# Second attention of a two-layer sequence kernel: output projection per head in two held PSUM banks, one bank for transposes, probabilities scaled on ScalarE

## The chip, the cores and the metric

The kernel runs on the 8 cores of one Trainium2 chip. Cores 0 to 3 carry the first sequence, cores 4 to 7 the second; every core computes the whole sequence up to the last layers and keeps one block of 128 tokens of the result. The metric is the device time of the slowest core in microseconds (us). Engines are named as the profile names them: PE (TensorE matmuls), PEld (its weight loads), DVE (VectorE), ACT (ScalarE), POOL (GpSimd), SP (SyncE, which issues the DMAs).

## The reference, cut to what matters

Two layers: an attention with 16 heads of width 16, then an attention with 16 heads of width 128 and a mixture of experts (layer 0); then a state-space block and a second mixture of experts (layer 1). The change lies in the second attention, which gets the normalized tokens `h` (512 tokens of width 256 on each core):

```python
q = (h @ wq + bq).reshape(b, s, H, HD).transpose(0, 2, 1, 3)   # H = 16, HD = 128; k, v alike
q = q * cos + _rotate_half(q) * sin                            # k alike
scores = jnp.einsum('bhqd,bhkd->bhqk', q, k) / math.sqrt(HD)
scores = jnp.where(causal[None, None], scores, jnp.finfo(jnp.float32).min)
probs = jax.nn.softmax(scores.astype(jnp.float32), axis=-1).astype(q.dtype)
out = jnp.einsum('bhqk,bhkd->bhqd', probs, v)
out = out.transpose(0, 2, 1, 3).reshape(b, s, H * HD)
return out @ wo + bo
```

The result is added to the tokens and normalized.

## The kernel before, in words

The program is a row of blocks with a barrier between them; the second attention is one block, with an instruction list written by hand for each engine and semaphores between them. It works in 64 steps, `s = 4h + i`: head `h` (0 to 15) and query block `i` (0 to 3, 128 queries each). Step `s` scores the queries of block `i` against the `128(i+1)` keys before them, so the widths are 128, 256, 384 and 512.

One step's data goes this way. PE `scores(s)` writes one of two banks `sc` (three split-precision matmuls and a mask matmul); DVE takes the row maximum `b_nmax` (L867); ACT takes the exponential into `b_pr` and the row sum with it (L800); one step later DVE inverts the sum (L872) and multiplies the probabilities by it in place (L875). PE `turn(s)` transposes them into one of two banks `tp`, three steps behind (`LAG`); ACT copies them to `b_prT` (L807). At the last step of a head PE `weigh(h-1)` multiplies the previous head's transposed probabilities by its values into bank `ob`, and ACT `out_head` adds the bias and stores the head's result in `b_attT` (L778), which has room for all 16 heads.

Ahead of the steps, for later heads: PE `project(h+2, c)` makes queries (c=0) and keys (c=1) of head h+2, DVE `rotate` applies the rotary embedding in three pieces for each (L846, L850), POOL adds the pieces (L901), ACT rounds the sum to the high part (L785) and POOL takes the low part (L909). `values` makes the values of two heads in two halves. ACT `split_qk`, `split_v` and their POOL halves split the weights that SP loads into high and low parts. Three banks `xb` are shared by projections and values in a rota of two heads (`xb_of`, `xb_of_values`), so the work that stands beside a step differs between even and odd heads (`ahead`, `ROTATE`).

The output projection takes one matmul of 256 columns for each head and block of tokens, 64 in all, and needs a bank for each of the four token blocks. The three `xb` banks and one `sc` bank become free for that only near the end: from step 57 on, `out_project_early` puts four such matmuls into each step for heads 0 to 12 and blocks 0 to 2 (39 of them); the other 25 follow the last `weigh`. DVE then adds each token block to the tokens (L884) and normalizes it.

Of the kernel before, what the change touches and what calls it, by code (L numbers as in the profile page):

```python
# [64 lines left out]
def build_program(nc, a, out):  # L65
    top = ExitStack()
    with top:
# [503 lines left out]
        with lay:  # L571
# [8 lines left out]
            attT = sb("b_attT", [P, B_H, S], ctx=lay)  # L580
# [3 lines left out]
            sc, tp, ob, xb = bank[0:2], bank[2:4], bank[4], bank[5:8]  # L584

            op = (xb[2], xb[1], xb[0], sc[0])
            EARLY, PER_STEP = B_H - 3, 4

            def xb_of(h, c):

                return xb[c + 1 - h % 2]

            def xb_of_values(i, c):
                return xb[2 * (1 - c)] if i else sc[c]

            with nc.Block() as blk:
                @blk.sync
                def _(sp):
# [5 lines left out]
                    for h in range(2, B_H):  # L604
# [10 lines left out]
                        if h == 4:  # L615
                            sp.dma_start(wo[:, :, :], a["b_wo"].rearrange("(h p) n -> p h n", p=P)).then_inc(sem("b_wo"), 16)

                @blk.tensor
                def _(pe):
                    def wait_bank(h, c):  # L620

                        if h % 2 == 1 and c == 0 and h > 3:
                            pe.wait_ge(sem("b_val"), h - 1)
                        elif h % 2 == 0 and c == 1 and h > 2:
# [4 lines left out]
                    def project(h, c):  # L629
                        pe.wait_ge(sem("b_wqk_lo"), h + 1)  # L630
                        wait_bank(h, c)
                        x = xb_of(h, c)
# [36 lines left out]
                    def turn(s):  # L669
                        pe.wait_ge(sem("b_pr"), s + 1)  # L670
                        if s >= 2:
                            pe.wait_ge(sem("b_prT"), s - 1)
                        for j in range(s % NT + 1):
                            ins = pe.transpose(tp[s % 2][:, j * P:(j + 1) * P], pr[s % (LAG + 1)][:, j * P:(j + 1) * P],  # L674
                                               ident[:, :])
# [12 lines left out]
                    def ahead(h, i):  # L688

                        if h % 2 == 1:  # L690
                            if i < 2 and h + 2 < B_H:
                                project(h + 2, i)
                            if i == 3 and h + 1 < B_H:
                                values((h + 1) // 2, 0)
                        else:
                            if i == 0 and h:
                                values(h // 2, 1)
                            if i in (1, 3) and h + 2 < B_H:
                                project(h + 2, i // 2)

                    def out_project(t, heads):

                        for h in heads:
                            ins = pe.matmul(op[t][:, 0:D], attT[:, h, t * P:(t + 1) * P], wo[:, h, :],  # L704
                                            start=(h == 0), stop=(h == B_H - 1))
                        return ins

                    def out_project_early(n):

                        for k in range(n * PER_STEP, min((n + 1) * PER_STEP, 3 * EARLY)):  # L710
                            t, h = k // EARLY, k % EARLY
                            if k == 0:
                                pe.wait_ge(sem("b_wo"), 16)
                                pe.wait_ge(sem("b_out"), EARLY)
                            if h == 0:

                                if t == 1:
                                    pe.wait_ge(sem("b_parts"), 6 * B_H)
                                else:
                                    pe.wait_ge(sem("b_val"), B_H - 1 + t // 2)  # L720
                            out_project(t, (h,))

# [7 lines left out]
                    FIRST = NT * (B_H - 2)  # L730
# [10 lines left out]
                    for n in range(LAG):  # L741
                        turn(B_STEPS - LAG + n)
                        out_project_early(B_STEPS - FIRST - 1 + n)
                    weigh(B_H - 1)


                    pe.wait_ge(sem("b_exp"), B_STEPS)
                    out_project(NT - 1, range(4))
                    pe.wait_ge(sem("b_out"), B_H)
                    for t in range(NT - 1):  # L750
                        out_project(t, range(EARLY, B_H)).then_inc(sem("b_oproj"), 1)
                    out_project(NT - 1, range(4, B_H)).then_inc(sem("b_oproj"), 1)
                    pe.wait_ge(sem("b_h"), NT)
# [3 lines left out]
                def _(act):  # L757
# [35 lines left out]
                    for s in range(B_STEPS + LAG):  # L793
# [18 lines left out]
                        if i == 0 and h >= 2:  # L812
                            out_head(h - 2)
# [1015 lines left out]
```

## Time and profile before

| | |
|---|---|
| three runs | 534.76, 537.63 and 557.3 us; median 537.63 us |
| profiled execution, its own time | 535.34 us |
| its span, slowest core (core 0) | 533.4 us; the eight cores 521.5 to 533.4 us |
| busy over the span | PE 431.8 us (81%), DVE 354.8 (67%), ACT 283.1 (53%), POOL 209.8 in 172 instructions (39%) |
| second attention on core 0 | from 114.66 us (first projection) to 328.99 us (last variance) |
| granted TensorE clock, core 0 | 0.906 on the mean of the span |

The span runs from the first to the last instruction of the slowest core; the time of an execution is 1.9 us longer. PE's busy time counts matmuls from issue to a modelled end, and they overlap; how long a piece of PE work holds the engine is read from the start of one matmul to the start of the next.

### The profile page before, as it was taken

To read this page: it belongs to the slowest core of one execution; us is meant where nothing else is said; L and a number is where in the kernel's file an instruction comes from. 1 tells how busy PE (TensorE), PEld (TensorE's weight loads), DVE (VectorE), ACT (ScalarE), POOL (GpSimd) and SP (SyncE) were. 2 spreads that over 40 slices of the span, in tenths; PEclk is the share of its full clock that TensorE was granted. 3 is DMA by queue.
4 is the path that set the end of the run, shared out by engine and by line. 5 is a ranking of instruction groups with operands and counts; after the bars stand their busy time and mean duration, and the time that the engine had idled before them with its cause. 6 is when DMAs were issued, how large, how long until landed. Compare 5 with 4: busy or idle time off the path is not lost. (4 is left out here: it accounts for less than half of the span.)

```text
span 533.4 us, 7747 instructions; the slowest of 8 cores (521.5 to 533.4 us)
## 1 busy us (share of the span) xinstructions
PE 431.8 (81%) x2544; PEld 317.9 (60%) x2544; DVE 354.8 (67%) x793; ACT 283.1 (53%) x690; POOL 209.8 (39%) x172
## 2 busy tenths in 40 slices
PE   3999998758889989889898997996575377776596
PEld 1565665636677767677677885785423365553354
DVE  0566566466969889898895305677466788886421
ACT  1657658213555666656655421323237799997221
POOL 1000000308676667765773001225000879896000
PEclk9989889978989999999998998589588589999599
DMA  7700000021431111021000000400495000000000
GB/s 188 209 2 2 1 2 1 1 59 62 116 103 60 32 49 41 21 79 41 1 1 2 1 1 0 159 0 2 108 300 202 0 2 0 2 1 0 1 0 11
DMA packets 16028, 24.81 MB, mean 47 GB/s; under 512 B 4431, under 2 KB 8531, under 8 KB 15732
## 3 DMA queue, kind: packets, MB, share of 16 engines
q1 hardware_dynamic: 15988, 24.32, 15.1%
q8 instruction: 21, 0.34, 0.3%
q14 instruction: 19, 0.16, 0.1%
HBM read 24.18 MB, written 0.13 MB: 46 GB/s over the span
## 5 line engine op out<-in xcount | busy, mean ns | idle before, releaser
L800 ACT ACTIVATE b_pr<-psum,b_nmax 128x128 f32<-128x128 f32 (+1 forms) x64 | 33.7, 527 | 55.8 <-DVE b_nmax L867 55.6
L901 POOL TENSOR_TENSOR b_qk<-b_part 128x512 f32<-128x512 f32 x32 | 43.2, 1354 | 40.1 <-DVE b_part L850 40.0
L1332 PEld LDWEIGHTS psum<-c_diag,c_duT 128*128 128x128 f32 x256 | 32.3, 204 | 31.0 <-ACT c_diag L1414 24.8
L1332 PE MATMUL psum<-c_diag,c_duT 128*128 128x128 f32 x256 | 35.2, 293 | 19.0 <-ACT c_diag L1414 13.6
L867 DVE TENSOR_REDUCE b_nmax<-psum 128x1 f32<-128x128 f32 (+1 forms) x64 | 31.3, 490 | 27.7 <-PE psum L666 26.5
L850 DVE SCALAR_TENSOR_TENSOR b_part<-psum,b_bqk,b_rope 64x512 f32<-64x512 f32 x64 | 48.0, 750 | 2.1
L875 DVE TENSOR_SCALAR b_pr<-b_pr,b_rsum 128x128 f32<-128x128 f32 (+1 forms) x64 | 47.7, 746 | 2.3
L909 POOL TENSOR_TENSOR b_qk_l<-b_qk,b_qk_h 128x512 fp32r<-128x512 f32 x32 | 41.1, 1297 | 15.4 <-ACT b_qk_h L785 11.8
L1588 POOL TENSOR_TENSOR c_dbu<-c_du,c_bs 128x512 f32<-128x512 f32 x32 | 40.3, 1279 | 7.1 <-ACT c_bs L1406 6.4
L635 PE MATMUL psum<-xh,b_wqk_h 128*128 128x512 f32 x64 | 29.0, 453 | 15.9 <-DVE b_part L850 11.4
L518 DVE TENSOR_REDUCE a_nmax<-psum 128x2 f32<-128x256 f32 (+3 forms) x32 | 26.3, 822 | 21.4 <-PE psum L345 21.0
L558 POOL TENSOR_TENSOR b_wqk_l<-b_wqk,b_wqk_h 128x512 fp32r<-128x512 f32 x2 | 2.5, 1264 | 96.3 <-ACT b_wqk_h L469 96.3
L458 ACT ACTIVATE a_pr<-psum,a_nmax 128x128 f32<-128x128 f32 (+3 forms) x64 | 33.1, 524 | 5.9 <-DVE a_nmax L518 5.4
L704 PE MATMUL psum<-b_wo,b_attT 128*128 128x256 f32 x128 | 30.7, 390 | 2.2 <-ACT b_attT L778 2.2
L354 PE MATMUL psum<-ident,a_pr 128*128 128x128 f32 x160 | 26.3, 299 | 4.6 <-DVE a_prT L525 4.5
L674 PE MATMUL psum<-ident,b_pr 128*128 128x128 f32 x160 | 28.6, 277 | 0.0
L663 PE MATMUL psum<-b_qk_h 128*128 128x128 f32 (+1 forms) x64 | 26.0, 407 | 2.9 <-POOL b_qk_l L909 2.9
L846 DVE SCALAR_TENSOR_TENSOR b_part<-psum,b_bqk,b_rope 128x512 f32<-128x512 f32 x32 | 23.8, 743 | 5.3 <-PE psum L637 5.0
L704 PEld LDWEIGHTS psum<-b_wo,b_attT 128*128 128x128 f32 x128 | 24.0, 195 | 5.2 <-issue 2.3
L637 PE MATMUL psum<-xl,b_wqk_h 128*128 128x512 f32 x64 | 26.4, 412 | 0.0
L636 PE MATMUL psum<-xh,b_wqk_l 128*128 128x512 f32 x64 | 26.3, 410 | 0.0
L155 POOL TENSOR_TENSOR rstd<-var_eps,power 128x2 f32<-128x2 f32 (+1 forms) x4 | 2.6, 651 | 59.8 <-DVE var_eps L120 59.8
(265 smaller groups left out, 1244.8 us busy)
## 6 DMA issues: line engine op xcount, KB each, us to landing
b_wqk<-in_b_wqk SPq DMA_DIRECT2D x16, 256.0 KB, 3.0
d_up<-in_d_wup SPq DMA_DIRECT2D x8, 512.0 KB, 11.6
b_wv<-in_b_wv SPq DMA_DIRECT2D x8, 256.0 KB, 2.7
b_wo<-in_b_wo SPq DMA_DIRECT2D x1, 2048.0 KB, 11.4
d_dn<-in_d_wdn SPq DMA_DIRECT2D x8, 256.0 KB, 11.7
a_wqkv<-in_a_wqkv SPq DMA_DIRECT2D x4, 384.0 KB, 6.6
b_rope<-in_b_rope SPq DMA_DIRECT2D x1, 1024.0 KB, 8.7
m_up<-in_m_wup SPq DMA_DIRECT2D x4, 256.0 KB, 3.2
```

What stands on the lines that cost most here:

```text
L458: act.activation(pr[s % 6][:, 0:w], sc_of(u, n)[:, 0:w], ACT.Exp, bias=nmax[:, s:s + 1], scale=1.0, accum_out=ssum[:, s:s + 1]).then_inc(s ...
L635: pe.matmul(x[:, :], wh, xh[:, kt, :], start=(kt == 0), stop=False)
L674: ins = pe.transpose(tp[s % 2][:, j * P:(j + 1) * P], pr[s % (LAG + 1)][:, j * P:(j + 1) * P], ident[:, :])
L704: ins = pe.matmul(op[t][:, 0:D], attT[:, h, t * P:(t + 1) * P], wo[:, h, :], start=(h == 0), stop=(h == B_H - 1))
L800: act.activation(pr[s % (LAG + 1)][:, 0:w], sc[s % 2][:, 0:w], ACT.Exp, bias=nmax[:, s:s + 1], scale=1.0, accum_out=ssum[:, s:s + 1]).then ...
L850: ins = v.scalar_tensor_tensor(out=t[lo:lo + half_p, 1, :], in0=xb_of(h, c)[hi:hi + half_p, :], scalar=bqk[lo:lo + half_p, c, 1, h:h + 1], ...
L867: v.tensor_reduce(nmax[:, s:s + 1], sc[s % 2][:, 0:w], AX.X, ALU.max, negate=True).then_inc(sem("b_max"), 1)
L875: v.tensor_scalar(p, p, rsum[:, s - 1:s], None, ALU.mult).then_inc(sem("b_pr"), 1)
L901: pool.tensor_tensor(qk[c][:, :], part[c][:, 0, :], part[c][:, 1, :], ALU.add).then_inc(sem("b_qk"), 1)
L909: pool.tensor_tensor(qk_l[h % 2][c][:, :], qk[c][:, :], qk_h[h % 2][c][:, :].bitcast(F32), ALU.subtract).then_inc(sem("b_qk_lo"), 1)
L1332: ins = pe.matmul(TURNED[r % 3][:, j * P:(j + 1) * P], duT[k][:, j * P:(j + 1) * P], diag[n % 2][:, j, :], start=True, stop=True)
L1588: pool.tensor_tensor(dbu[r % 4][:, :], du[:, m, :], bs[n % 2][:, :], ALU.mult).then_inc(sem("c_dbu"), 1)
```

## The change

- **Banks.** `xb` shrinks from three banks to two, `tp` from two to one, and two banks `acc` hold the output of all four token blocks (two blocks in each) through the whole stage. Two matmuls with a zero matrix open them at the start of the block, after a POOL memset; all projections then add to them.
- **Output projection.** `out_project(h-2, t)` runs inside head h: token blocks 0 and 1 at i=0, block 2 at i=1, block 3 at i=2. It waits for `out_head(h-2)` at i=0. What is left after the last step are heads 14 and 15. `b_attT` becomes three buffers, and wo (2 MB) is loaded two heads earlier in SP's list.
- **Scaling.** The multiplication by the inverse row sum moves from DVE to ACT (`ACT.Copy` with a scale for each partition), right behind the next step's exponential. DVE keeps the reciprocal.
- **Order.** `project(h+2, i)` stands at i=0 and 1 in every head, half of `values` at i=2; `weigh(h-1)` is issued ahead of `turn(s-3)`; `turn(s)` waits for the copy of step s-1 in place of s-2. DVE's rotary pieces have one order for all heads. On POOL the add and the weight splits change places. On ACT `out_head` moves ahead of the copy, behind the scaling.

```diff
-            attT = sb("b_attT", [P, B_H, S], ctx=lay)
+            attT = [sb(f"b_attT{i}", [P, S], ctx=lay) for i in range(3)]
...
-            sc, tp, ob, xb = bank[0:2], bank[2:4], bank[4], bank[5:8]
...
+            sc, tp, ob, xb, acc = bank[0:2], bank[2], bank[3], bank[4:6], bank[6:8]
...
-                        if h == 4:
+                        if h == 2:
                             sp.dma_start(wo[:, :, :], a["b_wo"].rearrange("(h p) n -> p h n", p=P)).then_inc(sem("b_wo"), 16)
...
+                    def project(h, c):
+                        pe.wait_ge(sem("b_wqk_lo"), h + 1)
+                        if c == 0 and h >= 4:
                             pe.wait_ge(sem("b_val"), h - 1)
                         elif h:
-                            pe.wait_ge(sem("b_parts"), 6 * (h - 1) + 3 * (2 - h % 2))
...
+                            pe.wait_ge(sem("b_parts"), 6 * (h - 1) + 3 * (c + 1))
...
-                            pe.wait_ge(sem("b_parts"), 12 * i + 6 + 3 * c)
+                            during = 2 * i - 1 + c
+                            if during + 2 < B_H:
+                                pe.wait_ge(sem("b_parts"), 6 * (during + 2) + 3)
...
                         pe.wait_ge(sem("b_pr"), s + 1)
-                        if s >= 2:
-                            pe.wait_ge(sem("b_prT"), s - 1)
+                        if s:
+                            pe.wait_ge(sem("b_prT"), s)
...
+                    def out_project(h, t):
+                        if t == 0:
+                            pe.wait_ge(sem("b_out"), h + 1)
+                        if t == 0 and h == 0:
+                            pe.wait_ge(sem("b_wo"), 16)
+                        pe.matmul(total(t), attT[h % 3][:, t * P:(t + 1) * P], wo[:, h, :],
+                                  start=False, stop=(h == B_H - 1 and t % 2 == 1)).then_inc(sem("b_oproj"), 1)
+
+                    pe.wait_ge(sem("b_none"), 1)
+                    for n in range(2):
+
+                        pe.matmul(acc[n][:, :], none_bf[:, :], ident_bf[:, :].unsqueeze(1).to_broadcast([P, NT, P]),
+                                  start=True, stop=False)
...
                         scores(s)
-                        ahead(h, i)
-                        if s > FIRST:
-                            out_project_early(s - FIRST - 1)
+                        if i < 2 and h + 2 < B_H:
+                            project(h + 2, i)
+                        if i == 2 and 0 < h < B_H - 1:
+                            values((h + 1) // 2, 1 - h % 2)
+                        if i == NT - 1 and h:
+                            weigh(h - 1)
                         if s >= LAG:
                             turn(s - LAG)
-                        if i == NT - 1 and h:
-                            weigh(h - 1)
...
+                        if h >= 2 and i < 3:
+                            for t in ((0, 1), (2,), (3,))[i]:
+                                out_project(h - 2, t)
...
+                        if 1 <= s <= B_STEPS:
+                            w = ((s - 1) % NT + 1) * P
+                            p = pr[(s - 1) % (LAG + 1)][:, 0:w]
+                            act.wait_ge(sem("b_rsum"), s)
+                            act.activation(p, p, ACT.Copy, scale=rsum[:, s - 1:s]).then_inc(sem("b_pr"), 1)
+                        if i == 0 and h >= 2:
+                            out_head(h - 2)
...
-                            p = pr[(s - 1) % (LAG + 1)][:, 0:w]
-                            v.tensor_scalar(p, p, rsum[:, s - 1:s], None, ALU.mult).then_inc(sem("b_pr"), 1)
...
+                        if h + 2 < B_H:
+                            add_up(h + 2, 0)
+                        if h % 2 == 0 and h < B_H - 2:
+                            split_v(h // 2 + 1)
                         if h + 3 < B_H:
                             split_qk(h + 3)
                         if h + 2 < B_H:
...
+                            add_up(h + 2, 1)
```

Three places where the lists change. The first is PE at i=0 of an odd head in the middle of the stage: the end of `project(h+2, 0)`, `turn` of two blocks, and the next step's scores. Before:

```order
L635 MATMUL psum<-xh,b_wqk_h1 128x512
L636 MATMUL psum<-xh,b_wqk_l1 128x512
L637 MATMUL psum<-xl,b_wqk_h1 128x512
L674 MATMUL psum<-ident,b_pr1 128x128 x2
L663 MATMUL psum<-b_qk_h11,b_qk_h10 128x256
L664 MATMUL psum<-b_qk_l11,b_qk_h10 128x256
L665 MATMUL psum<-b_qk_h11,b_qk_l10 128x256
```

and in the changed kernel:

```order
L627 MATMUL psum<-xh,b_wqk_h1 128x512
L628 MATMUL psum<-xh,b_wqk_l1 128x512
L629 MATMUL psum<-xl,b_wqk_h1 128x512
L670 MATMUL psum<-ident,b_pr1 128x128 x2
L689 MATMUL psum<-b_wo,b_attT0 128x256 x2
L659 MATMUL psum<-b_qk_h11,b_qk_h10 128x256
L660 MATMUL psum<-b_qk_l11,b_qk_h10 128x256
L661 MATMUL psum<-b_qk_h11,b_qk_l10 128x256
```

Two output projections now stand between the transposes and the next scores, and PE keeps its order, so the scores wait for whatever they wait for.

The second is ACT around the change from an even to an odd head: the exponential of the last block (512 wide) and of the first block of the next head (128 wide), with what stands behind each. Before:

```order
L800 ACTIVATE b_pr3,b_ssum<-psum,b_nmax 128x512
L807 ACTIVATE b_prT<-psum 128x128
L766 ACTIVATE b_wv_h<-b_wv 128x512
L800 ACTIVATE b_pr0,b_ssum<-psum,b_nmax 128x128
L807 ACTIVATE b_prT<-psum 128x2x128
L778 ACTIVATE b_attT<-psum,b_bv 128x512
```

and in the changed kernel:

```order
L774 ACTIVATE b_pr3,b_ssum<-psum,b_nmax 128x512
L780 ACTIVATE b_pr2<-b_pr2,b_rsum 128x384
L788 ACTIVATE b_prT<-psum 128x128
L774 ACTIVATE b_pr0,b_ssum<-psum,b_nmax 128x128
L780 ACTIVATE b_pr3<-b_pr3,b_rsum 128x512
L752 ACTIVATE b_attT0<-psum,b_bv 128x512
L788 ACTIVATE b_prT<-psum 128x2x128
```

A scaling (L780) follows every exponential, and the head's result (L752) stands behind the exponential of its step and the 512-wide scaling.

The third is PE behind the last step: transposes of the last two blocks, the last `weigh`, and what is left of the output projection. Before:

```order
L674 MATMUL psum<-ident,b_pr2 128x128 x3
L704 MATMUL psum<-b_wo,b_attT 128x256 x4
L674 MATMUL psum<-ident,b_pr3 128x128 x4
L704 MATMUL psum<-b_wo,b_attT 128x256 x3
L684 MATMUL psum<-scratch,b_val1 128x512
L684 MATMUL psum<-scratch,b_val1 128x384
L684 MATMUL psum<-scratch,b_val1 128x256
L684 MATMUL psum<-scratch,b_val1 128x128
L704 MATMUL psum<-b_wo,b_attT 128x256 x25
```

and in the changed kernel:

```order
L670 MATMUL psum<-ident,b_pr2 128x128 x3
L689 MATMUL psum<-b_wo,b_attT2 128x256 x4
L670 MATMUL psum<-ident,b_pr3 128x128 x4
L680 MATMUL psum<-scratch,b_val1 128x512
L680 MATMUL psum<-scratch,b_val1 128x384
L680 MATMUL psum<-scratch,b_val1 128x256
L680 MATMUL psum<-scratch,b_val1 128x128
L689 MATMUL psum<-b_wo,b_attT0 128x256 x4
```

The 25 projections at the end have become 4.

## Rows read from the trace of the kernel before

**Rows 1.** Busy time of each engine in three stretches of the stage, core 0.
```profile
core 0: us, PE busy (x) PEld busy (x) DVE busy (x) ACT busy (x) POOL busy (x), PEclk, DMA share, GB/s
149.50:283.00 133.50, 123.02 (x712) 97.44 (x710) 118.57 (x217) 81.68 (x213) 89.41 (x70) 0.99 0.12 35
283.00:308.70 25.70, 23.85 (x114) 19.05 (x115) 10.16 (x25) 11.90 (x31) 5.08 (x4) 0.93 0.01 2
308.70:329.00 20.30, 18.95 (x92) 15.85 (x90) 4.47 (x15) 2.73 (x5) 0.71 (x1) 1.00 0.00 0
```

**Rows 2.** DVE's scaling in 149.5 to 283 us: by line, then by shape.
```profile
L875 DVE TENSOR_SCALAR b_pr<-b_pr,b_rsum 128x512 f32<-128x512 f32 (+3 forms) x48 | 38.1, 794 | 1.7
...
L875 DVE TENSOR_SCALAR b_pr<-b_pr,b_rsum 128x256 f32<-128x256 f32 x12 | 16.0, 1333 | 0.4
...
L875 DVE TENSOR_SCALAR b_pr<-b_pr,b_rsum 128x384 f32<-128x384 f32 x12 | 5.6, 464 | 0.4
```

**Rows 3.** Waits in the same stretch: us in total, times, longest.
```profile
PE psum L635 <- DVE b_part L850: 8.4, 5, 1.7
```

**Rows 4.** PE's order of time in heads 8 and 9: start us, us, instruction.
```profile
203.78 0.31 PE L663 MATMUL psum<-b_qk_h 128*128 128x128 f32 x1
...
204.19 0.48 PE L635 MATMUL psum<-xh,b_wqk_h 128*128 128x512 f32 x1
...
205.68 0.38 PE L674 MATMUL psum<-ident,b_pr 128*128 128x128 f32 x2
...
209.89 0.36 PE L648 MATMUL psum<-b_wv_h,xh 128*128 128x256 f32 x1
...
211.36 0.27 PE L674 MATMUL psum<-ident,b_pr 128*128 128x128 f32 x1
...
223.54 0.27 PE L674 MATMUL psum<-ident,b_pr 128*128 128x128 f32 x1
223.65 2.32 PE L684 MATMUL psum<-scratch,b_val 128*128 128x512 f32 x8
225.72 0.31 PE L663 MATMUL psum<-b_qk_h 128*128 128x128 f32 x1
```

**Rows 5.** ACT in 149.5 to 283 us by line: busy, mean ns of one.
```profile
L785 ACT ACTIVATE b_qk_h<-b_qk 128x512 fp32r<-128x512 f32 x24 | 14.4, 626 | 0.0
...
L778 ACT ACTIVATE b_attT<-psum,b_bv 128x512 f32<-128x512 f32 x12 | 8.3, 690 | 0.0
```

**Rows 6.** From scores to exponential in head 15, i=0, in order of time.
```profile
296.17 0.31 PE L663 MATMUL psum<-b_qk_h 128*128 128x128 f32 x1
...
297.14 0.37 ACT L800 ACTIVATE b_pr<-psum,b_nmax 128x128 f32<-128x128 f32 x1 [2.56 <-DVE b_nmax L867]
```

**Rows 7.** PE at the start of the stage and in heads 1 and 2, in order of time.
```profile
116.08 0.63 PE L635 MATMUL psum<-xh,b_wqk_h 128*128 128x512 f32 x1
...
117.36 0.63 PE L635 MATMUL psum<-xh,b_wqk_h 128*128 128x512 f32 x1
...
136.96 0.47 PE L635 MATMUL psum<-xh,b_wqk_h 128*128 128x512 f32 x1 [1.77 <-DVE b_part L850]
...
148.52 0.33 PE L663 MATMUL psum<-b_qk_h 128*128 128x128 f32 x1 [1.87 <-POOL b_qk_l L909]
```

**Rows 8.** The last two heads and the end of the stage, in order of time.
```profile
282.95 0.37 ACT L800 ACTIVATE b_pr<-psum,b_nmax 128x128 f32<-128x128 f32 x1 [1.66 <-DVE b_nmax L867]
...
308.80 0.38 PE L674 MATMUL psum<-ident,b_pr 128*128 128x128 f32 x2
...
314.54 2.32 PE L684 MATMUL psum<-scratch,b_val 128*128 128x512 f32 x8
316.69 10.96 PE L704 MATMUL psum<-b_wo,b_attT 128*128 128x256 f32 x50
...
327.69 0.42 DVE L884 TENSOR_TENSOR pre<-psum,pre 128x256 f32<-128x256 f32 x1 [4.08 <-PE psum L704]
...
328.82 0.17 DVE L120 TENSOR_SCALAR var_eps<-mv 128x2 f32<-128x2 f32 x1
```

More of the change, by code:

```diff
@@ L686, in weigh @@
                         ins.then_inc(sem("b_weighed"), 1)
[L688 to L721, printed above, removed]
+                    def out_project(h, t):
[9 more added lines that the diff above has]
+                                  start=True, stop=False)
                     pe.wait_ge(sem("x_lo"), 2)
@@ L733, in _ @@
                         scores(s)
-                        ahead(h, i)
-                        if s > FIRST:
-                            out_project_early(s - FIRST - 1)
+                        if i < 2 and h + 2 < B_H:
[4 more added lines that the diff above has]
+                            weigh(h - 1)
                         if s >= LAG:
                             turn(s - LAG)
-                        if i == NT - 1 and h:
-                            weigh(h - 1)
-                    for n in range(LAG):
-                        turn(B_STEPS - LAG + n)
-                        out_project_early(B_STEPS - FIRST - 1 + n)
-                    weigh(B_H - 1)
[L747 to L753, printed above, removed]
+                        if h >= 2 and i < 3:
+                            for t in ((0, 1), (2,), (3,))[i]:
+                                out_project(h - 2, t)
+                    turn(B_STEPS - 3)
+                    turn(B_STEPS - 2)
+                    for t in range(NT):
+                        out_project(B_H - 2, t)
+                    turn(B_STEPS - 1)
+                    weigh(B_H - 1)
+                    for t in range(NT):
+                        out_project(B_H - 1, t)
                     transpose_tokens(pe, nrm, sem("b_nrm"), sem("b_turn2"))
@@ L777, in out_head @@
                         act.wait_ge(sem("b_weighed"), h + 1)
-                        act.activation(attT[:, h, :], ob[:, :], ACT.Identity, bias=bv[:, h:h + 1]).then_inc(sem("b_out"), 1)
+                        if h >= 3:
+                            act.wait_ge(sem("b_oproj"), NT * (h - 2))
+                        act.activation(attT[h % 3][:, :], ob[:, :], ACT.Identity, bias=bv[:, h:h + 1]).then_inc(sem("b_out"), 1)
                     def split_head(h, c):
@@ L853, in rotate @@
                             ins.then_inc(sem("b_parts"), 1)
[L856 to L857 removed]
+                    ROTATE = ((0, 0),), ((0, 1), (0, 2)), ((1, 0), (1, 1)), ((1, 2),)
                     v.wait_ge(sem("b_small"), 64)
@@ L893, in _, with add_up, split_head @@
                 def _(pool):
[L894 to L910 removed]
+                    def add_up(h, c):
+                        pool.wait_ge(sem("b_parts"), 6 * h + 3 * (c + 1))
+                        if h:
+                            pool.wait_ge(sem("b_qk_hi"), 2 * (h - 1) + c + 1)
+                            pool.wait_ge(sem("b_qk_lo"), 2 * (h - 1) + c + 1)
+                        pool.tensor_tensor(qk[c][:, :], part[c][:, 0, :], part[c][:, 1, :],
+                                           ALU.add).then_inc(sem("b_qk"), 1)
+                    def split_head(h, c):
+                        pool.wait_ge(sem("b_qk_hi"), 2 * h + c + 1)
+                        if h >= 2:
+                            pool.wait_ge(sem("b_scores"), NT * (h - 1))
+                        pool.tensor_tensor(qk_l[h % 2][c][:, :], qk[c][:, :], qk_h[h % 2][c][:, :].bitcast(F32),
+                                           ALU.subtract).then_inc(sem("b_qk_lo"), 1)
                     def split_qk(h):
@@ L922, in split_v @@
                                            ALU.subtract).then_inc(sem("b_wv_lo"), 1)
-                    add_up(0)
-                    split_heads(0)
+                    pool.memset(none_bf[:, :], 0.0).then_inc(sem("b_none"), 1)
+                    for c in range(2):
+                        add_up(0, c)
+                    for c in range(2):
+                        split_head(0, c)
                     split_qk(2)
-                    add_up(1)
+                    for c in range(2):
+                        add_up(1, c)
                     for h in range(B_H):
                         if h + 1 < B_H:
-                            split_heads(h + 1)
+                            split_head(h + 1, 0)
+                            split_head(h + 1, 1)
+                        if h + 2 < B_H:
+                            add_up(h + 2, 0)
+                        if h % 2 == 0 and h < B_H - 2:
+                            split_v(h // 2 + 1)
                         if h + 3 < B_H:
```

77 lines of the change are left out of this document (20 added, 57 removed).

## The prediction

> **What bounds the kernel now.** I read the busy time by stretches first, to see which engine is near full where the change acts. From 149.5 to 283 us, heads 2 to 13, DVE is busy 118.57 of 133.5 us and PE 123.02, ACT only 81.68 [rows 1]; PE's figure overlaps itself, so its real load needs starts. Next the order of time of PE over heads 8 and 9, which shows what one head of PE work holds. From the first scores of head 8 to its last transpose lie 7.58 us without a gap over 0.3 (203.78 to 211.36), the transpose of one block holds 0.11 (223.54 to 223.65) and an unhindered `weigh` 2.07 (223.65 to 225.72) [rows 4]: 9.76 us for a head. Two heads took 225.72 - 203.78 = 21.94 us, 10.97 each, so PE waits 1.2 us a head. The waits name the largest part: projections wait for DVE's rotary pieces to free a bank, 5 times for 8.4 us [rows 3]. DVE is late because of the scaling: 48 in this stretch take 38.1 us, 794 ns each, and the 256-wide one 1,333 ns where the wider 384 takes 464 [rows 2]. So the loop is paced by DVE with PE close behind. Last I read the end of the stage. From 283 to 329 us DVE is nearly idle and PE full [rows 1]: here the output projection is the bound, down to 50 records in 10.96 us behind the last `weigh` [rows 8].
>
> **The change part by part.** A matmul of the output projection leaves two records, so 50 records are 25 matmuls, 0.438 us each [rows 8], 1.75 us for a head's four. All 64 cost 28 us of PE before and after; the change moves them from where PE is full into the loop, where PE had 1.2 us a head to spare.
>
> *Scaling.* It takes 3.2 us a head from DVE (38.1/12) [rows 2]; what stays is (118.57 - 38.1)/12 = 6.7 us. That is far under PE's 9.76, so the waits of rows 3 go, and PE is the next to be late: the relief is worth at most the 1.2 us a head.
>
> Row and rule: the 256-wide scaling takes 1,333 ns against 464 for a wider one [rows 2], while POOL works 89.41 of 133.5 us [rows 1]. The Trainium skill, SBUF — State Buffer, section Who interferes with whom, says that such a VectorE operation takes a port pair shared with GpSimd, and that whichever is second blocks for the whole instruction; the rows agree. By that rule the move would free DVE of more than the arithmetic; the sum here is limited by PE either way.
>
> On ACT no row shows the scaling itself. Bounds at 512 columns: 0.49 us would be as cheap as anything DVE did, and I take no less; a 512-wide copy from SBUF takes 0.626 and one with a pointer for each partition 0.690 [rows 5]; the dear end is DVE's disturbed 1.33 [rows 2]. I take 0.6, nearest to the copies. Over a head four scalings add about 1.9 us to ACT's 6.8 (81.68/12) [rows 1], 8.7 in all, with PE at 11.5: ACT does not become the bound by load.
>
> The row on ACT, 626 ns for 512 columns [rows 5], is dearer than DVE's undisturbed 464 for 384 [rows 2]. The Trainium skill, ScalarE: Activation LUTs, section Rules for kernel authors, says to put multiplications on VectorE and not on ScalarE. By that rule the move loses; here the trace says that DVE's price is the disturbed one, 794 ns on the mean, so by the row ScalarE is not dearer.
>
> *Start.* Before the first projection come a POOL memset and two zeroing matmuls of 512 columns. At the clock of that place three matmuls take 117.36 - 116.08 = 1.28 us, 0.43 each [rows 7]: 0.86, and for the memset and its hand-over between nothing and the 1.2 us of a mean POOL instruction. I take +1.0. The load of wo moves ahead of the weights of head 3; I take nothing for that, and up to 2 us if these come late.
>
> *Heads 0 and 1.* PE waits 1.77 us for rotary pieces and 1.87 us at the first scores of head 2, for POOL [rows 7]. The second goes: DVE's pieces for head 2 are done within head 0 in the new order, so POOL has them early. The first stays in another form: on POOL the weight split for head 3 now stands behind an add and the split of the values' weights, two POOL instructions or some 2.4 us later. I take -2.0, between 0 and -3.6.
>
> *Heads 2 to 13.* PE's work becomes 9.76 + 1.75 = 11.51 us a head. At i=0 a new wait comes: the output projection needs `out_head(h-2)`, which ACT runs behind this step's exponential and the 512-wide scaling. From the start of the scores to the exponential 0.97 us [rows 6], exponential and sum about 0.4, scaling 0.6, `out_head` 0.69 [rows 5], hand-over 0.1: 2.75. PE gets there after scores and projection, 205.68 - 203.78 = 1.90 [rows 4], and two transposes, 0.2: it waits 0.65. Behind it on PE stand the next scores, and DVE and ACT wait for those. I followed the other waits through a head. The single transpose bank: each copy ends 1 to 3 us ahead of the next `turn`, since a projection, `values` or `weigh` lies between. `weigh(h-1)`: the copy it needs is ready 0.5 us ahead. `values`: its bank is free 0.5 us ahead. Even heads let POOL's weight split end 0.7 us late for the next projection, inside that wait. So 11.51 + 0.65 = 12.2 us. Unnamed waits I add from before: 12 heads from 148.52 [rows 7] to 282.95 - 0.97 = 281.98 [rows 8, 6] took 133.5 us; less 12 x 9.76 and the 8.4 named there remain 8.0, 0.66 a head. The rows do not split it further; part of it is queueing on DVE, which the change removes, so I take 0.2, with 0 and 0.66 as ends. 12 x 12.4 = 148.8 against 133.5: **+15.3 us**.
>
> *Heads 14 and 15.* Before, 308.80 - 281.98 = 26.8 us [rows 8]. After, no projection (two of 205.68 - 204.19 = 1.49 [rows 4]): 9.76 - 2.98 + 1.75 = 8.5 in head 14 and without `values` (211.36 - 209.89 = 1.47 [rows 4]) 7.1 in head 15. The wait at i=0 grows to 2.75 - 0.41 - 0.2 = 2.1 in each, as no projection covers it, and late copies add 0.6: 20.4. **-6.4 us**.
>
> *End.* Before, from the last `weigh` (314.54) to the last variance (328.82 + 0.17) 14.45 us [rows 8]. After: `weigh` 2.1, the way over `out_head` 1.0, two output projections 0.9, the way to DVE 0.2, then four blocks on DVE at 328.99 - 327.69 = 1.3 each [rows 8], 5.2, since the blocks come faster than DVE takes them: 9.4. The stretch from 308.80 to 314.54 loses 14 of its 22 records but gains waits of each transpose for the copy before it; I take -0.3. **-5.3 us**.
>
> Sum: +1.0 - 2.0 + 15.3 - 6.4 - 5.3 = +2.6. On the profiled execution's own 535.34 us that is 537.9; the profiled time lies 2.3 us under the median of the three runs, 537.63, whose fastest is 534.76. I forecast **538 us**, no change that can be told: this kernel's measurement resolves about 2%, here 10.7 us.
>
> **The rivals.**
>
> *PE runs without waits.* If the head's result reaches PE in time (ACT's exponential and scaling overlap more than I take) and no unnamed wait is left, a head is 11.51: 12 x 0.9 = 10.7 us less, 527. For it: PE is full in the last 20 us without a gap [rows 1]. Against: the chain of 2.75 us has its rows. Still within 2%. For over 2% faster, heads 0 and 1 would have to give 3.6 as well and the start nothing: 524.
>
> *ScalarE's queue sets the head (slower).* Place: `out_head` at i=0 and the copy ahead of `weigh` at i=3, both now behind a scaling. Price: if a 512-wide scaling takes 1.33 us, the dear end, the wait at i=0 is 1.4 in place of 0.65, and the copy for `weigh`, with 0.5 in hand, is late by about 0.2: 0.9 a head, 12 x 0.9 = 10.8, 549. It decides from a scaling of about 1.2 us, or from hand-overs that add as much; 546 is 2% slower. For: PE now asks ACT for something in every step with a bank fewer. Against: SBUF copies on ACT take 0.63 every time [rows 5].
>
> *The end does not shrink.* If heads 14 and 15 are held by the chain scores, maximum, exponential, scaling, transpose, copy, and the last blocks come to DVE late, half of the 11.5 us stays: 544.
>
> *DVE's relief paces the loop.* That needs PE to have room; with 11.51 us of PE work in a head it has none, so I give it no chance of its own beyond the first rival.
>
> **How the numbers follow.** The forecast, 534 to 543 by its own ends, 0.55; PE without waits 0.17, of it 0.05 beyond 2%; ScalarE's queue 0.18, of it 0.15 beyond 2%; the end that does not shrink 0.10, of it 0.03 beyond. Faster 0.05, same 0.77, slower 0.18. For 8 in 10 the range leaves out the outer half of the first rival and the upper third of the slow ones: 529 to 547.
>
> **What would show it.** Right: scalings on ACT of 0.4 to 0.7 us; DVE busy near 6.7 us a head; heads 2 to 13 at 12.0 to 12.7 us each; PE waiting for `b_attT` by some 0.7 us at each i=0; no wait of projections for rotary pieces in the loop; the last `weigh` followed by 8 records in place of 50, and about 10 us from it to the last variance. Wrong: heads of 11.5 us or of 13 and more, scalings over 1 us, or PE waiting elsewhere, above all `turn` for the copies or a projection for POOL's weight split.

## The result and the profile after

Changed kernel 539.09 us median, kernel before 534.88 us on the same chip: ratio 1.0076, interval 1.0063 to 1.0089. No change by the 2% bound, with a small loss that 20 runs of each resolve. The profiled execution took 538.74 us (before 535.34).

To see where 3.4 us went I cut the second attention at the same points as in the prediction: first projection, exponentials that open heads 0, 2 and 14, last variance. These are the rows cut at in the kernel after, core 0, in order of time, with the last `weigh` and the matmuls behind it:
```profile
128.94 0.37 ACT L774 ACTIVATE b_pr<-psum,b_nmax 128x128 f32<-128x128 f32 x1 [2.55 <-DVE b_nmax L841]
...
150.58 0.37 ACT L774 ACTIVATE b_pr<-psum,b_nmax 128x128 f32<-128x128 f32 x1 [0.41 <-DVE b_nmax L841]
...
296.76 0.37 ACT L774 ACTIVATE b_pr<-psum,b_nmax 128x128 f32<-128x128 f32 x1 [0.41 <-DVE b_nmax L841]
...
323.78 2.42 PE L680 MATMUL psum<-scratch,b_val 128*128 128x512 f32 x8 [0.69 <-ACT scratch L788]
...
326.98 1.99 PE L689 MATMUL psum<-b_wo,b_attT 128*128 128x256 f32 x8 [0.78 <-ACT b_attT L752]
...
332.54 0.17 DVE L120 TENSOR_SCALAR var_eps<-mv 128x2 f32<-128x2 f32 x1
```
The same cuts in every kernel that was profiled, core 0, us; "one of these" is "heads 2 to 13" over 12, and "start" runs from the first projection to the first exponential:

| kernel | start | heads 0, 1 | heads 2 to 13 | one of these | heads 14, 15 and end | sum |
|---|---|---|---|---|---|---|
| before | 14.19 | 20.65 | 133.45 | 11.12 | 46.04 | 214.33 |
| after | 13.97 | 21.64 | 146.18 | 12.18 | 35.95 | 217.74 |
| after, scaling back on VectorE | 14.09 | 21.76 | 145.42 | 12.12 | 32.25 | 213.52 |
| before, scaling on ScalarE | 14.13 | 18.34 | 117.21 | 9.77 | 45.42 | 195.10 |
| after, projections one step later | 14.24 | 21.23 | 138.32 | 11.53 | 33.19 | 206.98 |
| after, POOL's order mended | 13.98 | 18.89 | 146.16 | 12.18 | 36.00 | 215.03 |
| both of the last two | 14.06 | 18.84 | 138.56 | 11.55 | 34.01 | 205.47 |
| after, late projections, scaling on VectorE | 13.98 | 21.95 | 150.45 | 12.54 | 31.29 | 217.67 |
| before, scaling on ScalarE, one transpose bank | 14.09 | 18.39 | 120.11 | 10.01 | 45.41 | 198.00 |
| before, scaling on ScalarE, end not waiting for head 12 | 14.14 | 18.32 | 117.17 | 9.76 | 44.88 | 194.51 |
| before, POOL's sums narrowed | 14.14 | 19.76 | 121.46 | 10.12 | 44.94 | 200.30 |

So 12.7 us were lost in the loop, 10.1 won at the end, 1.0 lost in heads 0 and 1. The busy times of core 0 of after (columns as in rows 1), heads 2 to 13, then to the last `weigh`, then to the last variance:
```profile
150.58:296.76 146.18, 141.24 (x793) 113.17 (x791) 81.99 (x168) 106.31 (x260) 86.26 (x69) 1.00 0.10 32
296.76:323.78 27.02, 21.11 (x110) 16.19 (x108) 4.46 (x16) 17.23 (x43) 3.82 (x3) 0.94 0.00 1
323.78:332.71 8.93, 4.42 (x16) 2.87 (x16) 4.15 (x15) 0.69 (x1) 0.71 (x1) 1.00 0.00 0
```
Against [rows 1], VectorE falls from 118.57 of 133.5 us to 81.99 of 146.18, 6.8 us a head; ScalarE rises to 8.9; TensorE stays near full. The end has turned over: before, TensorE was full there, now it works 4.42 of the last 8.93 us.

ScalarE in heads 2 to 13 of after, by line and shape (busy, mean ns of one):
```profile
L780 ACT ACTIVATE b_pr<-b_pr,b_rsum 128x512 f32<-128x512 f32 x12 | 8.6, 713 | 0.0
L752 ACT ACTIVATE b_attT<-psum,b_bv 128x512 f32<-128x512 f32 x12 | 8.1, 675 | 0.0
L780 ACT ACTIVATE b_pr<-b_pr,b_rsum 128x384 f32<-128x384 f32 x12 | 7.4, 615 | 0.0
...
L780 ACT ACTIVATE b_pr<-b_pr,b_rsum 128x128 f32<-128x128 f32 x12 | 4.7, 392 | 0.0
```
TensorE's waits in the same stretch of after (us in total, times, longest), and its order of time in heads 8 and 9:
```profile
PE psum L627 <- POOL b_wqk_l L883: 2.4, 6, 0.4
PE psum L689 <- ACT b_attT L752: 2.4, 6, 0.4
```
```profile
222.71 0.31 PE L659 MATMUL psum<-b_qk_h 128*128 128x128 f32 x1
...
225.37 1.13 PE L689 MATMUL psum<-b_wo,b_attT 128*128 128x256 f32 x4 [0.40 <-ACT b_attT L752]
...
234.90 0.31 PE L659 MATMUL psum<-b_qk_h 128*128 128x128 f32 x1
...
235.90 0.50 PE L627 MATMUL psum<-xh,b_wqk_h 128*128 128x512 f32 x1 [0.40 <-POOL b_wqk_l L883]
```
The wait of [rows 3] for rotary pieces is gone. In its place each head has one short wait in its first step, in even heads for the result of head h-2 and in odd heads for POOL's split of the weights: 234.90 - 222.71 = 12.19 us a head.

Heads 0 and 1 of after, POOL and TensorE in order of time:
```profile
135.97 1.27 POOL L889 TENSOR_TENSOR b_wv_l<-b_wv,b_wv_h 128x512 fp32r<-128x512 f32 x1 [0.49 <-ACT b_wv_h L738]
...
137.19 1.27 POOL L883 TENSOR_TENSOR b_wqk_l<-b_wqk,b_wqk_h 128x512 fp32r<-128x512 f32 x1
```
```profile
138.51 0.50 PE L627 MATMUL psum<-xh,b_wqk_h 128*128 128x512 f32 x1 [2.80 <-POOL b_wqk_l L883]
...
139.51 0.63 PE L627 MATMUL psum<-xh,b_wqk_h 128*128 128x512 f32 x1
```
The projection of head 3 stands 2.80 us for a split that POOL takes up only behind the values' split. Right behind the wait the matmuls last 0.63 us, as at the half clock of [rows 7], and from 139 to 143 us the granted clock is 0.57, where before it was 1.00. Another such spell stands in head 14: behind a wait of 1.55 us that ends at 298.46 the granted clock is 0.50 from 300 to 302 us.

### The profile page after: what moved, and what is told of

It is laid out like the page before. It is cut to its first block and busy times, and to the rows that moved or that the text cites. A ratio compares the mean times of both kernels' runs of the same rounds, so it can differ in the third digit from the quotient of the medians.

```text
span 536.7 us, 7765 instructions; the slowest of 8 cores (527.7 to 536.7 us)
## 1 busy us (share of the span) xinstructions
PE 435.4 (81%) x2546; PEld 319.2 (59%) x2546; DVE 308.6 (57%) x729; ACT 314.9 (59%) x754; POOL 207.7 (39%) x173
## 5 line engine op out<-in xcount | busy, mean ns | idle before, releaser
L870 POOL TENSOR_TENSOR b_qk<-b_part 128x512 f32<-128x512 f32 x32 | 40.9, 1281 | 9.3 <-DVE b_part L825 9.3
L689 PE MATMUL psum<-b_wo,b_attT 128*128 128x256 f32 x128 | 36.5, 393 | 6.3 <-ACT b_attT L752 6.3
L780 ACT ACTIVATE b_pr<-b_pr,b_rsum 128x128 f32<-128x128 f32 (+1 forms) x64 | 35.4, 553 | 0.0
L659 PE MATMUL psum<-b_qk_h 128*128 128x128 f32 (+1 forms) x64 | 30.0, 469 | 1.9 <-POOL b_qk_l L877 1.4
L759 ACT ACTIVATE b_qk_h<-b_qk 128x512 fp32r<-128x512 f32 x32 | 20.0, 626 | 12.3 <-POOL b_qk L870 12.3
L689 PEld LDWEIGHTS psum<-b_wo,b_attT 128*128 128x128 f32 x128 | 21.1, 192 | 9.5 <-ACT b_attT L752 8.4
## 6 DMA issues: line engine op xcount, KB each, us to landing
d_dn<-in_d_wdn SPq DMA_DIRECT2D x8, 256.0 KB, 11.4
```

Source lines behind the costliest of these rows:

```text
L659: pe.matmul(sc[s % 2][:, 0:w], q_h[:, i * P:w], k_h[:, 0:w], start=True, stop=False)
L689: pe.matmul(total(t), attT[h % 3][:, t * P:(t + 1) * P], wo[:, h, :], start=False, stop=(h == B_H - 1 and t % 2 == 1)).then_inc(sem("b_opr ...
L780: act.activation(p, p, ACT.Copy, scale=rsum[:, s - 1:s]).then_inc(sem("b_pr"), 1)
L870: pool.tensor_tensor(qk[c][:, :], part[c][:, 0, :], part[c][:, 1, :], ALU.add).then_inc(sem("b_qk"), 1)
```

## The experiments

My theory after the result: TensorE's own work paces the changed loop, 9.76 us a head and 1.75 of output projection, and the rest of a head is the wait for the result of head h-2, which ScalarE delivers behind the exponential and the scaling. The gain of ScalarE's scaling was then spent on moving projections into a full loop. Rivals: ScalarE's queue or the single transpose bank paces it, or VectorE's relief was worth little.

**Before, with only the scaling moved to ScalarE.**
```diff
+                            act.wait_ge(sem("b_rsum"), s)
+                            act.activation(p, p, ACT.Copy, scale=rsum[:, s - 1:s]).then_inc(sem("b_pr"), 1)
...
-                            v.tensor_scalar(p, p, rsum[:, s - 1:s], None, ALU.mult).then_inc(sem("b_pr"), 1)
```


> The kernel before with this one part of the change alone: the scaling on ScalarE, right behind the next exponential. Theory (before, VectorE's scalings make TensorE wait, and TensorE has 9.76 us a head): the waits for rotary pieces go, heads 2 to 13 fall from 11.12 to 10.2 to 10.5 us, 7 to 11 us in all: 524 to 528. Rival (ScalarE's queue sets the pace once it scales): the exponentials and copies come later by as much as VectorE gains, heads stay at 10.9 to 11.3 and the time at 532 to 537.

515.16 us, ratio 0.962 (0.9582 to 0.9657): the sign of the theory, and further than it said. Its heads 2 to 13, busy times on core 0:
```profile
146.88:264.09 117.21, 117.21 (x698) 93.89 (x697) 80.81 (x169) 102.39 (x260) 87.63 (x70) 1.00 0.15 47
```
TensorE is busy in all 117.21 us: 9.77 a head, the 9.76 of work read from [rows 4] with nothing between. So not only the named waits of [rows 3] went but the unnamed ones as well: all 1.35 us a head, and 2.3 us in heads 0 and 1. Of the 1.35, 1.21 are in every head (from exponential to exponential, two heads took 21.95 us before and take 19.53 now). The rest, 1.6 us, stands in heads 2 and 3 alone, which took 23.59 before and 19.55 now: before, the wait of 1.87 us [rows 7] is followed by a spell of half clock (0.50 granted from 150 to 152 us), and here the wait is 0.66 and the clock stays at 1.00. This half of the change alone beats both kernels.

**After, with the output projections one step later** (one each at i=1 and 2, two at i=3), so that the head's result has a step more to come.
```diff
-                        if h >= 2 and i < 3:
-                            for t in ((0, 1), (2,), (3,))[i]:
+                        if h >= 2 and i > 0:
+                            for t in ((0,), (1,), (2, 3))[i - 1]:
```


> The changed kernel with the four output projections of a head moved one step on: block 0 at i=1, block 1 at i=2, blocks 2 and 3 at i=3, so that the head's result is long there. Theory (TensorE's work plus its wait for the head's result): the wait of about 0.5 us goes, heads 2 to 13 fall from 12.18 to 11.6 to 11.8 us, 5 to 7 us in all; the wait in heads 14 and 15 goes too, 2 to 3 us: 530 to 534. Rival (ScalarE's queue sets the pace): what is ahead on ScalarE does not change, heads stay at 12.1 to 12.2, 537 to 540.

528.69 us, ratio 0.9872 (0.9828 to 0.9916), 1.3 us under the range of the theory. Heads 2 to 13, core 0, and two of TensorE's waits at the end:
```profile
145.55:283.87 138.32, 138.32 (x796) 112.91 (x794) 80.85 (x169) 104.35 (x261) 86.13 (x69) 1.00 0.12 33
```
```profile
285.93 0.52 PE L670 MATMUL psum<-ident,b_pr 128*128 128x128 f32 x3 [1.77 <-ACT scratch L788]
...
304.76 0.52 PE L670 MATMUL psum<-ident,b_pr 128*128 128x128 f32 x3 [0.84 <-ACT scratch L788]
```
Again full, 11.53 us a head: 9.77 and 1.76 for four projections. So the wait in a head of after was 12.18 - 11.53 = 0.65 us, and ScalarE's queue paces nothing once the projections stand later. Against the kernel above, which differs by where the projections stand and by what had to go with that (the bank, the order of steps), this one pays 12 x 1.76 = 21.1 us in the loop and 2.9 in heads 0 and 1, and gets back 45.42 - 33.19 = 12.2 at the end. Of the missing 8.9 us, 7.6 are named waits of TensorE: its last heads leave six of 0.6 to 1.8 us, 6.45 in sum (two are shown), where the other kernel has one of 1.16; and behind the last matmul TensorE waits 4.10 us for VectorE's last blocks where the other waits 1.80.

**After, with the scaling back on VectorE.**
```diff
-                            act.activation(p, p, ACT.Copy, scale=rsum[:, s - 1:s]).then_inc(sem("b_pr"), 1)
...
+                            v.tensor_scalar(p, p, rsum[:, s - 1:s], None, ALU.mult).then_inc(sem("b_pr"), 1)
```


> The changed kernel with the scaling of the probabilities back on VectorE, all else as changed. Theory (TensorE sets the loop: 11.5 us of its work in a head plus its wait for the head's result at i=0): VectorE has 6.7 + 3.2 = 9.9 us a head, under TensorE's 11.5, and the head's result comes 0.6 us earlier because no scaling stands ahead of it, so heads 2 to 13 go from 12.18 to 11.6 to 12.0 us and the time from 539 to 532 to 537. Rival (VectorE's relief carries the changed loop): with the disturbed scalings VectorE is late for the rotary pieces again, now with two banks in place of three, heads take 12.7 us or more and the time is 545 or more.

535.15 us, ratio to before 0.9994 (0.9974 to 1.0014), 4 us under after. That lies in the theory's range, but not for its reason: the theory put the gain into the loop, and there the edit is worth nothing either way (12.12 against 12.18). TensorE's waits in heads 2 to 13, and its first wait in head 14, in after and then here:
```profile
PE psum L627 <- POOL b_wqk_l L882: 3.1, 6, 0.5
PE psum L689 <- ACT b_attT L752: 0.2, 1, 0.2
```
```profile
298.46 1.13 PE L689 MATMUL psum<-b_wo,b_attT 128*128 128x256 f32 x4 [1.55 <-ACT b_attT L752]
```
```profile
294.18 1.13 PE L689 MATMUL psum<-b_wo,b_attT 128*128 128x256 f32 x4 [0.94 <-ACT b_attT L752]
```
The wait for the head's result is gone from the loop but for one of 0.2 us, and the odd heads keep the wait for POOL's weight split: by the starts of their scores they take some 12.5 us, the even ones 11.7 to 12.0. No run has this kernel with POOL's order mended, so what VectorE's scaling would cost in that loop is open. The 3.7 us are at the end. Head 14 is 2.2 us shorter: its wait for the result of head 12 falls from 1.55 to 0.94 us, and the half clock that follows it in after does not come (1.00 up to the last `weigh`). From head 15 to the last `weigh` 1.5 us go: the same wait again, and two waits for copies, 0.51 and 1.05 us in after, 0.22 and 0.56 here. That exponential and scaling of the last heads now stand on two engines fits these shorter waits; no run takes it apart from the clock.

**After, late projections and scaling on VectorE** (both edits above), to see whether ScalarE is simply the dearer place.

> The changed kernel with the output projections one step later and the scaling back on VectorE. The late projections alone gave 528.69 us with a head of 11.53 us. If TensorE's work is the floor and VectorE's scaling, 1,228 and 1,168 ns at 512 and 384 columns in the first version with it, holds the loop above that floor, a head takes 11.9 to 12.2 us, 12 heads cost 4 to 8 us, and the last heads give 1 back: 532 to 536. If, as the rival has it, the scaling on ScalarE is simply the dearer one in the changed order, as its 4 us between 539.09 and 535.15 suggest, this is faster than the late projections alone: 524 to 526.

539.26 us, ratio 1.0105 (1.0066 to 1.0144): the rival falls, and the time lies 3 us over the theory's range. With the wait for the result gone, moving the scaling to ScalarE is worth 10.6 us (539.26 to 528.69). In heads 2 to 13 TensorE now waits for VectorE's rotary pieces in each head, and the scalings on VectorE, all shapes, are these:
```profile
PE psum L644 <- DVE b_part L820: 10.5, 12, 0.9
```
```profile
L844 DVE TENSOR_SCALAR b_pr<-b_pr,b_rsum 128x512 f32<-128x512 f32 (+3 forms) x48 | 51.9, 1080 | 1.7
```
Some of them between POOL's instructions, in order of time:
```profile
223.59 1.28 POOL L876 TENSOR_TENSOR b_qk_l<-b_qk,b_qk_h 128x512 fp32r<-128x512 f32 x1 [0.83 <-ACT b_qk_h L759]
224.14 0.81 DVE L844 TENSOR_SCALAR b_pr<-b_pr,b_rsum 128x128 f32<-128x128 f32 x1
...
227.11 1.29 POOL L869 TENSOR_TENSOR b_qk<-b_part 128x512 f32<-128x512 f32 x1
227.34 1.21 DVE L844 TENSOR_SCALAR b_pr<-b_pr,b_rsum 128x256 f32<-128x256 f32 x1
```
A scaling of 128 columns that starts in a POOL instruction ends at 224.95, 0.08 us behind that instruction's 224.87; the one of 256 columns at 228.55, 0.15 behind 228.40. What it costs here is the rest of POOL's instruction, and a little for its own width. The Trainium skill, SBUF — State Buffer, section Who interferes with whom, says that the two engines share a port pair under an exclusive lock; these rows agree.

**Before, with POOL's sums and remainders for 64 of 512 columns from head 2 on** (the other columns are left out), scaling on VectorE as it was.
```diff
-                            pool.tensor_tensor(qk[c][:, :], part[c][:, 0, :], part[c][:, 1, :],
+                            n = S if h < 2 else 64
+                            pool.tensor_tensor(qk[c][:, 0:n], part[c][:, 0, 0:n], part[c][:, 1, 0:n],
...
```


> The kernel before, scaling on VectorE, with POOL's sum of the rotary pieces and its remainder of queries and keys made for 64 of the 512 columns from head 2 on (the other columns are left out, so that POOL holds about 1.1 us less in each of four instructions of a head). VectorE's work is the same. If a scaling on VectorE is dear because it ends only behind a POOL instruction that runs at its start, the scalings fall from 794 ns on the mean toward 290 to 490 ns each, VectorE's load to about 8.4 us a head, TensorE sets the loop at 9.8 to 10.2 us a head in place of 11.12, and the kernel takes 517 to 523 us. If the scaling is dear by itself, or VectorE's load is the limit whatever POOL does, the scalings stay near 794 ns and the head near 11 us: 531 to 535.

521.93 us, ratio 0.9749 (0.9708 to 0.979). VectorE's scalings in heads 2 to 13:
```profile
L875 DVE TENSOR_SCALAR b_pr<-b_pr,b_rsum 128x512 f32<-128x512 f32 (+3 forms) x48 | 25.1, 523 | 1.7
```
TensorE's wait for rotary pieces in the same heads, 8.4 us before [rows 3]:
```profile
PE psum L635 <- DVE b_part L850: 4.0, 6, 1.1
```
From 794 ns [rows 2] to 523 with VectorE's work untouched, and a head from 11.12 to 10.12. The 523 are above the 290 to 490 expected; POOL's splits of the weights stay 512 columns wide. So POOL made the scaling dear, and with it VectorE the bound. Part of the gain may be POOL's own results coming earlier; the run does not separate that.

**After, with POOL's weight split ahead of the values' split** (on ScalarE the splits that feed them likewise).
```diff
+                        if h + 3 < B_H:
+                            split_qk(h + 3)
                         if h % 2 == 0 and h < B_H - 2:
                             split_v(h // 2 + 1)
-                        if h + 3 < B_H:
-                            split_qk(h + 3)
```


> The changed kernel with the weight split for head h+3 ahead of the split of the values' weights, on ScalarE and GpSimd. Theory (the wait of 2.8 us at the first projection for head 3 comes from GpSimd's order; in the loop the 0.4 us wait of odd heads for the weight split is covered by the wait for the head's result): head 1 shortens by 1.5 to 3 us, heads 2 to 13 stay at 12.1 to 12.2: 536 to 538. Rival one (in the loop the weight split sets the odd heads): heads fall by 0.2 each besides, 533 to 535. Rival two (the wait in head 1 comes from the load of wo, which moved ahead of these weights): no change, 538.5 to 540.

535.71 us, ratio 1.0007 (0.9985 to 1.0029): 3.4 us under after, between the ranges of the theory (536 to 538) and of rival one (533 to 535), but with the loop as the theory has it. Rival two, the load of wo, falls. TensorE's wait in head 1:
```profile
138.63 0.50 PE L627 MATMUL psum<-xh,b_wqk_h 128*128 128x512 f32 x1 [1.57 <-POOL b_wqk_l L883]
```
The wait shrinks by 1.23 us, and heads 0 and 1 by 2.75: the half clock behind the wait does not come here (1.00 from 139 to 143 us). The loop stays at 12.18, though POOL's 0.40 us waits there are gone: they lay inside the wait for the head's result, which TensorE now has in 11 of the heads (4.4 us) where after had it in 6 (2.4).

**Late projections and POOL's order together.**

> The changed kernel with the output projections one step later and the split of the projection's weights ahead of that of the values' weights. The first alone gave 528.69 us, the second alone took 2.75 us from heads 0 and 1 of the profiled stage (21.64 to 18.89 us). If the two are separate, the wait for a head's result in the loop and the wait for POOL in head 1, they add up: 525 to 527, heads at 11.53 us and heads 0 and 1 at 18.5 to 19 us. If the late projections had already taken the slack that POOL's order gave, nothing is added: 528 to 529.

525.93 us, ratio 0.9854 (0.9816 to 0.9892): the two add up. This is the best form of the changed order here, and 10.8 us above the scaling alone: in the stage 21.3 more in the loop and 0.5 in heads 0 and 1, against 11.4 less at the end.

**Before, scaling on ScalarE and one transpose bank** (`tp[0]` in place of `tp[s % 2]`, and each `turn` waits for the copy before it).

> The kernel before with the scaling on ScalarE and, besides, one transpose bank in place of two. With ScalarE's scaling alone a head took 9.77 us and the kernel 515.16. If TensorE's own work sets the loop and each copy out of the bank ends ahead of the next transposes, since a projection, the values, a weighing or four output projections stand between two of them, a head stays at 9.8 to 9.9 us and the kernel at 515 to 517. If the single bank has a price of its own, TensorE waits 0.5 to 1 us a head for the copy, 12 to 14 heads of it: 522 to 529.

518.21 us, ratio 0.9712 (0.9675 to 0.9749): 3 us for the bank, 0.24 a head, between the two cases and nearer the first. Its place is the third step of a head, which in that order has no other work between two transposes; on TensorE in head 8:
```profile
209.94 0.23 PE L666 MATMUL psum<-mask_bf,ident_bf 128*128 128x128 bf16 x1
210.25 0.63 PE L674 MATMUL psum<-ident,b_pr 128*128 128x128 f32 x4
```
0.31 us between starts here, 0.06 with two banks.

**Before, scaling on ScalarE, first end projections not waiting for head 12.**
```diff
+                                pe.wait_ge(sem("b_out"), EARLY - 1)
+                            if k == EARLY - 1:
                                 pe.wait_ge(sem("b_out"), EARLY)
```


> The kernel before with the scaling on ScalarE, 515.16 us, and the first output projections at the end wait for the heads that they read, not for head 12 as well. In that kernel's end this is TensorE's one wait, 1.16 us. If TensorE sets the end, it is gone: 513.5 to 514.5. If the wait only moves to the next transposes or scores, because VectorE and ScalarE set the pace of the last heads, 515 to 515.5.

515.09 us, ratio 0.9652 (0.9614 to 0.9691), the same as without the edit. The wait of 1.16 us became one of 0.62 for another bank:
```profile
260.89 1.97 PE L704 MATMUL psum<-b_wo,b_attT 128*128 128x256 f32 x8 [0.62 <-ACT b_val L774]
```

## Why the prediction was right, and where it was not

The time came out 1 us above the forecast, but not every step held: errors of 3.0, 2.6 and 2.1 us with both signs nearly cancelled, and that the sum came so close is luck. From the cuts above, in us, where "start" is the time of the first exponential in the span (128.94 against 128.85):

| term | predicted | measured |
|---|---|---|
| start | +1.0 | +0.1 |
| heads 0 and 1 | -2.0 | +1.0 |
| heads 2 to 13 | +15.3 | +12.7 |
| heads 14 and 15, to the last `weigh` | -6.7 (-6.4 and -0.3) | -4.6 |
| from there to the last variance | -5.0 | -5.5 |
| sum | +2.6 | +3.7 |

- **What bounds.** VectorE paced the loop with TensorE close behind: shown by the run with only the scaling moved, which lands on TensorE's 9.77 us. The 1.2 us a head of room was 1.21, and 1.6 us more in heads 2 and 3, the half clock.
- **Start.** The two zeroing matmuls stand 0.47 us ahead of the first projection (114.50 and 114.97 us) where 0.86 were taken, and TensorE's wait ahead of them is 4.59 us against 4.52 ahead of the first projection before: the memset adds next to nothing.
- **Scaling.** 0.71 us at 512 columns for the 0.6 taken, 2.2 us a head for 1.9, ScalarE 8.9 us a head for 8.7: as forecast, no bound. The rule of the Trainium skill to keep multiplications on VectorE (ScalarE: Activation LUTs, section Rules for kernel authors) holds for an undisturbed scaling (464 ns for 384 columns [rows 2] against ScalarE's 615) and not for the kernel: moved off VectorE alone, 19.7 us were won.
- **Heads 0 and 1: the step that failed.** The wait of 1.87 us did go, and the other did stay in POOL's form, as written, but it grew from 1.77 to 2.80 us, a spell of half clock followed it, and the balance of -2.0 had the wrong sign. The order on POOL cost more than the edit gave: 2.75 us came back in the run with the order mended, 1.23 of wait and 1.5 that go with the half clock. I had named POOL's two instructions, 2.4 us, but not what TensorE does behind such a wait.
- **Heads 2 to 13.** TensorE's work and the chain to `out_head` were sized right, 11.51 + 0.65 against 11.53 + 0.65. The allowance of 0.2 us a head for unnamed waits was the mis-sized part, 2.4 us in all. The 8.0 us that it was taken from were in part no such waits: 1.6 us are the half clock in heads 2 and 3, and 1.8 us are `weigh` waiting for copies, which the trace of before does name (L684 for L807, 6 times). All of them went when the scaling left VectorE; for the 4.6 us that remain, that they were VectorE's queue fits this and no row takes it apart. In the odd heads TensorE waits for POOL's weight split, one of the signs listed as wrong; mending POOL's order left the loop at 12.18, so it set nothing.
- **Heads 14 and 15.** 2.1 us less came back. TensorE's waits for copies came to 2.7 us (0.51, 0.46, 1.05 and, ahead of the last `weigh`, 0.69 in after) where I took 0.6, and the half clock in head 14, some 1.6 us by the comparison with the scaling back on VectorE, was in no term; against that, the wait for the head's result was 1.55 us in each for the 2.1 taken. The last stretch was sized to half a microsecond.
- **The rivals.** "TensorE runs without waits" gave 527; the late projections make that case in the loop and took 528.69. "ScalarE's queue" needed a scaling of 1.2 us and met 0.71. "The end does not shrink" held for 1.6 of the 6 us that it priced.

What the prediction did not ask is whether the two halves of the change belong together. The first half is worth 19.7 us; the second (projections in the loop, one bank, a new order of steps) took all of it and 4.2 us more. Of the 217.74 - 195.10 = 22.6 us between the two in the stage, 21.1 are projections in the loop, 7.8 the wait of 0.65 us a head, 3.3 heads 0 and 1 (2.75 of them POOL's order), less 9.5 at the end and 0.2 at the start. Open is what the single bank costs in the new order: its 3 us are shown only in the old one. In the new one TensorE is full in the loop with one bank, once the projections stand later; at the end of after, three transposes wait for the copy in front of them, 2.0 us in sum, and it is the single bank that makes a transpose wait for the copy directly before it.

## What to carry to other kernels

Price a change in its parts: here one edit frees an engine and the other spends the room, and only running each alone shows that the first is the better kernel. Work of a full engine that is moved from the end of a stage into its loop pays its whole time there, and gives back at the end only what was not filling waits. Before leaving a cheap elementwise step on VectorE, read its durations by shape: a narrow one that takes longer than a wide one is waiting for something, here POOL.

## What the runs showed of the hardware

- A scaling on VectorE that starts while POOL runs ends just behind POOL's instruction, by an amount that grows with its width: with the scaling back on VectorE, 46 of the 48 in heads 2 to 13 start so, and they end 0.08, 0.15, 0.22 and 0.28 us behind at 128, 256, 384 and 512 columns. The same 128 columns took 1,196 ns on the mean in one kernel (late projections) and 493 in another (the run just named) with the same work.
- Four POOL instructions a head narrowed to 64 columns took 0.39 and 0.32 us in place of 1.37 and 1.30, and brought the mean scaling on VectorE from 794 to 523 ns.
- Behind TensorE's waits of 2.80 us (after, head 1), 2.40 (scaling back on VectorE, the same place) and 1.87 (before, head 2) the granted clock fell to 0.50, 1.2 GHz; behind 1.57 us (POOL's order mended) and 1.77 (before, head 1) it stayed at 1.00. The length of the wait alone does not decide it: in after, two waits of 1.55 us stand in heads 14 and 15, and the clock fell behind the first and not behind the second. The spell in head 1 cost some 1.5 us, that in heads 2 and 3 of before 1.6.
